# A recommender tower: one more z per layer-1 outer product on ScalarE, and a fourth batch whose inner pairs are shared with VectorE

### What is the reference?

```python
e = jnp.stack([tbl_f[ids[:, f]] for f in range(16)], axis=1)     # 2048 x 16 x 256, f32
# three layers; x = e, xk = e at first
for i in range(3):
    z = einsum('bfe,bge->bfge', x, xk).reshape(B, 256, E)        # all pairs of fields
    z = relu(einsum('bcl,oc->bol', swapaxes(z, 1, 2), Ws[i]) + bs[i][None, :, None])
    z = z.sum(-1); outs.append(z)                                # 2048 x 16
    xk = broadcast_to(z[:, :, None], (B, 16, E))
h = concatenate([concatenate(outs, 1), dense_ctx], 1)            # 2048 x 64
y = relu(relu(h @ W_top1 + b_top1) @ W_top2 + b_top2) @ W_top3
```

### Which lines change?

Two constants change. `SLICES[1]` goes from 5 to 6, so that `slice_outer` makes six z of layer 1 in batches 0 to 14 and VectorE's pieces cover ten, as layer 2 already has it. `VECTOR_INNER` goes from batches 1, 6 and 11 to 1, 4, 8 and 12: in these VectorE makes the inner pairs of quad 0, and GpSimd's pair 0 covers quad 1 alone.

```diff
-VECTOR_INNER = (1, 6, 11)
+VECTOR_INNER = (1, 4, 8, 12)
 PIECES = 2
 OP = NF // PIECES
-SLICES = {1: 5, 2: 6}
+SLICES = {1: 6, 2: 6}
```

### What does the profiler show before the change?

One profiled execution on the slowest core, in us unless ns is written; L12 is line 12 of the kernel. 1 busy time (PEld: TensorE's weight loads), 2 busy tenths in 40 slices (PEclk: granted clock), 3 DMA queues, 4 the chain that ended last, 5 costly groups with the idle time before them and its releaser, 6 DMA issues.

```text
span 579.2 us, 10832 instructions
## 1 busy us (share of the span) xinstructions
PE 476.7 (82%) x4014; PEld 194.2 (34%) x4014; DVE 544.4 (94%) x332; ACT 498.4 (86%) x1470; POOL 467.9 (81%) x354
## 2 busy tenths in 40 slices
PE   6468876688877788798979888798889888799988
PEld 6212323232332323233333323243233423234345
DVE  1695999999999999999999999999999999999995
ACT  1141598989999999999999999999989998999876
POOL 6665788888888888888888888888888888897911
PEclk9679999998999999899999999899989999989999
DMA  3352121212121212222212122122222221210000
GB/s 98 92 145 74 55 63 58 64 56 74 56 64 55 74 55 66 73 72 57 65 56 72 56 65 74 55 65 76 56 71 58 63 74 55 65 56 11 1 2 0
DMA packets 14334, 35.43 MB, mean 61 GB/s; under 512 B 5493, under 2 KB 5879, under 8 KB 14266
## 3 DMA queue, kind: packets, MB, share of 16 engines
q0 software_dynamic: 12288, 33.57, 20.1%
q1 hardware_dynamic: 1994, 1.17, 0.8%
HBM read 34.71 MB, written 0.01 MB: 60 GB/s over the span
## 4 chain that ended last, share of the span: by engine, by line
DVE 42%; ACT 20%; issue 13%; PE 12%; POOL 10%; another core or an unknown queue 1%; DMA 1%; ACTq 0%; DVEq 0%; POOLq 0%
DVE prod L418 34%; ACT outer L619 10%; PE z_ps L810 7%; DVE outer L466 7%; POOL x_rows L327 6%; POOL intra L341 4%; ACT outer L609 3%; ACT sq L564 3%; PE t_ps L773 2%; ACT relu L575 1%; ACT xt L556 1%; DVE intra L445 1%; DVE outer L484 1%; DMA x_rows<-in_tbl,ids_sb 1%
## 5 line engine op out<-in xcount | busy, mean ns | idle before, releaser
L418 DVE TENSOR_TENSOR prod<-t_ps,xt 128x2048 f32<-128x2048 f32 x190 | 420.5, 2278 | 13.9 <-ACT xt L556 6.8
L327 POOL DMA_INDIRECT x_rows<-in_tbl,ids_sb x256 | 248.5, 971 | 71.8 <-issue 62.5
L619 ACT ACTIVATE outer<-outer,bias_sb 128x256 f32<-128x256 f32 x487 | 241.6, 513 | 5.9 <-DVE outer L466 5.7
L810 PE MATMUL z_ps<-prod,w_sb 128*32 128x512 f32 x1520 | 191.6, 612 | 40.5 <-DVE prod L418 29.7
L341 POOL TENSOR_TENSOR intra<-xt 128x1024 f32<-128x1024 f32 (+4 forms) x90 | 205.2, 2282 | 14.0 <-PE z_ps L810 8.7
L556 ACT ACTIVATE xt<-t_ps 128x512 f32<-128x512 f32 x128 | 74.6, 600 | 41.5 <-remote 20.4
L466 DVE TENSOR_TENSOR outer<-y_ps,z_all 128x1408 f32<-128x1408 f32 (+3 forms) x66 | 99.0, 1541 | 3.5 <-ACT outer L609 2.9
L619 ACT ACTIVATION_READ_ACCUMULATOR outer<-outer,bias_sb 128x1 f32 x487 | 100.0, 205 | 0.0
L773 PE MATMUL t_ps<-ident,x_rows 128*128 128x128 f32 x512 | 81.2, 288 | 17.6 <-DMA x_rows<-in_tbl,ids_sb 7.1
L810 PEld LDWEIGHTS z_ps<-prod,w_sb 128*32 128x32 f32 x1520 | 46.2, 111 | 132.4 <-issue 101.2
L773 PEld LDWEIGHTS t_ps<-ident,x_rows 128*128 128x128 f32 x512 | 56.0, 144 | 78.8 <-issue 57.9
(11 more groups left out here) (61 smaller groups left out, 208.0 us busy)
## 6 DMA issues: line engine op xcount, KB each, us to landing
x_rows<-in_tbl,ids_sb POOLq DMA_INDIRECT x256
w_sb<-in_w SPq DMA_DIRECT2D x1, 512.0 KB
feat<-in_dense SPq DMA_DIRECT2D x1, 128.0 KB
w_sb<-in_w SPq DMA_DIRECT2D x1, 128.0 KB
ids_sb<-in_ids SPq DMA_DIRECT2D x1, 120.0 KB
ident<-in_identity SPq DMA_DIRECT2D x1, 64.0 KB, 2.1
w_sb<-in_w0t SPq DMA_DIRECT2D x1, 64.0 KB
sel_sb<-in_sel SPq DMA_DIRECT2D x1, 48.0 KB
```

Source lines behind the costliest of these rows:

```text
L327: pool.indirect_dma_start(out=x_rows[:, par, f, :], out_offset=None, in_=tables[f], in_offset=bass.IndirectOffsetOnAxis(ap=ids_sb[:, NF * ...
L418: dve.tensor_tensor(prod[:, m % PROD_RING, half, :].rearrange("p (f g s) -> p f g s", f=QF, g=QF), t_ps[:, tbank(b, q, half), :, :].unsque ...
L619: act.activation(outer[:, o // OP, o % OP, :], outer[:, o // OP, o % OP, :], ACT.Relu, bias=bias12_sb[:, layer - 1, o:o + 1], accum_out=z_ ...
L810: mm = pe.matmul(z_ps[j * GR:(j + 1) * GR, m % 2, 0:n], w0_sb[:, half, slot, :], src[:, half, j * n:(j + 1) * n], start=(slot == 0 and hal ...
```

### How long did it take before?

| | before |
|---|---|
| time, median of 3 | 578.92 us |
| profiled execution: time, span | 581.12 us, 579.2 us |
| VectorE busy | 544.4 us (94%) |
| ScalarE busy | 498.4 us (86%) |
| TensorE busy | 476.7 us (82%) |
| GpSimd busy; idle in its gathers' issue | 467.9 us (81%); 62.5 us |
| VectorE products between quads, L418 | 190 x 2278 ns |
| inner pairs of quad 0 on VectorE, L445 | 1312 + 680 + 414 ns a batch |
| inner pairs of two quads on GpSimd, L341 | 3495 + 2388 + 1292 ns |
| of one quad | 1838 + 1292 + 747 ns |

### What happened to the run time?

New time over old: 1.0188, so slower.

The changed kernel took 590.62 us (median of 8 runs, 586.98 to 592.04) against 579.33 us of the kernel before, measured beside it. The ratio is 1.0188, 95% interval 1.0163 to 1.0214: 1.9% slower. Of all twelve runs of the changed kernel on record one took 580.65 us, four 587.0 to 588.6 us and seven 590.1 to 592.0 us. Runs more than 1.5% above the fastest of their kernel count as slow; without them the median of the changed kernel is 587.50 us, 1.4% above the kernel before, and the ratios of the experiments leave out two runs of ten in the third and two of ten in the last. The execution that was profiled took 587.5 us with a span of 585.7 us against 579.2 us before, so the trace shows 6.5 us of a loss that is about 11 us in the median.

A forecast was written before the change was run, and what follows sets the result against it. The prediction took VectorE to set most batches and GpSimd, falling behind, a few. It summed -1.5 (VectorE net) - 1.5 (GpSimd's lag) + 1 (slice waits) = -2.0 us to 577.0 us, 8 in 10 between 574.5 and 580.2 us.

The forecast's parts named there:

- The sixth slice takes 0.26 us per batch from VectorE: VectorE's layer-1 pieces: a pair falls from 3.14 to 2.88 us, 3.9 us over 15 batches.
- The fourth shared batch costs VectorE about 2.4 us, a net 1.5 us less, all on its path: VectorE's inner pairs in one more batch cost about 2.4 us; with the shorter pieces, VectorE nets 1.5 us less.
- GpSimd's lag shrinks and returns 1.5 us: Shared batches: GpSimd saves about 3.3 us in the fourth; of roughly 3 us VectorE lost to its lag, 1.5 us returns.
- 1 us of new waits on slices: ScalarE gets 15 more slices, 5.8 us, against some 16 us of uneven idle time; 1 us of new waits comes back.
- The strongest way to the other side: ScalarE, 0.38 us more per ordinary batch, becomes slowest; VectorE waits for each sixth slice: about 581 us; slower by over 0.2%: 0.16.

The follow-up runs named there:

- the third: The kernel before with one more scaled copy of 256 elements on ScalarE in each batch, into columns nothing reads: 584.87 us, ratio 1.0048.
- the last: The changed kernel with VectorE's three products in batches 4, 8 and 12 cut to four columns each: 578.91 us, ratio 0.9976.

### Why was the prediction wrong?

The prediction was 577.0 us, faster by some 2 us; the kernel took 590.62 us, 1.9% slower, outside the range.

The main cause: the inner pairs that VectorE takes over were put into turns of the loop in which VectorE sets the pace without a gap. A turn is the time from the start of VectorE's first layer-1 piece in one batch to the next. With the new list of shared batches alone, five slices kept, the kernel took 586.76 us, 1.25% more than before. With four shared batches at 1, 6, 10 and 13 instead of 1, 4, 8 and 12 it took 579.97 us, level with before. With the new list alone VectorE is busy from end to end in turns 4, 8 and 12, and the three products lengthen each by 3.2 to 3.3 us; in the changed kernel these turns grew by 3.02, 2.13 and 2.19 us, with groups of 3.35, 2.47 and 2.52 us. In turns 6, 10 and 13, where ScalarE also moves two or three results of the dense layers (MLP) and VectorE without the products stands idle for 1.2 to 1.4 us, they lengthen it by 0.2 to 0.4 us. The old list had one batch of each kind: in batch 6 the products cost 0.40 us, in batch 11 they cost 2.34 us. Three turns at 3.2 to 3.3 us in their place make 7.0 us more; the medians differ by 6.4 us.

The granted TensorE clock does not explain it: its mean was 0.968 in the trace before, 0.962 in that of the changed kernel, and 0.962 as well in the kernel with batches 1, 6, 10 and 13.

Step by step:

- "The sixth slice takes 0.26 us per batch from VectorE": the size was right (2.89 us for a pair of pieces, 3.14 us before), that it lies on the path was not. With the sixth slice alone VectorE was busy for 4.5 us less and the kernel took 582.26 us, 0.4% more, while the wait on the slices rose from 2.9 to 8.6 us.
- "The fourth shared batch costs VectorE about 2.4 us, a net 1.5 us less, all on its path": this is the step that failed most. It added up VectorE's work over the whole run, as if every turn were VectorE's and a product cost the same in each. By the turns the new list cost 7.0 us. One part of that is the place, 0.2 to 0.4 us in a turn with a gap against the whole group in a turn without one. The other is the length of a group: 1.89 us undisturbed and up to 3.35 us when a product of GpSimd ran among them. The 1.31 us of the first product was itself a mean over three batches, 0.95 us undisturbed and 1.53 and 1.45 us beside a product of GpSimd. In the changed kernel four groups took 10.2 us against 6.75 us for three before; with the 4 us saved on the pieces that left VectorE's busy time where it was.
- "GpSimd's lag shrinks and returns 1.5 us": no run shows that it returned anything. GpSimd had less to do and waited 17.2 us instead of 8.7 us for TensorE to free its buffer, and the turns in which VectorE had stood idle did not become shorter in sum (turns 9 and 10 took 32.95 and 33.89 us before, 33.35 and 33.72 us with the new list alone). That one batch takes GpSimd 33.86 us was read rightly; VectorE's turns of 32.2 us stood beside it for several batches in a row, so GpSimd did not set those.
- "1 us of new waits on slices": they were 8.5 us (from 2.9 to 11.4 us). ScalarE's 16 us of idle time were not room for 5.8 us of slices: with them alone the kernel became slower. Some of its idle time comes behind VectorE's work, as the 2.83 us behind the products of batch 4 in the changed kernel, when its slices were long done.
- The strongest way to the other side, that ScalarE becomes the slowest engine and the time is about 581 us, was near what the sixth slice alone did: 582.26 us. One more copy on ScalarE with everything else as before gave 584.87 us, ratio 1.0048 with an interval of 1.0010 to 1.0085. It is the smaller part. With ScalarE relieved by 0.42 us a batch the changed kernel still took 586.89 us, 1.1% more than before.

What stays open: how much of the loss the stall behind GpSimd is. In turns 4, 8 and 12 its share is some 1.4 us of the 3.2 to 3.3 us, as the turns grew by the whole length of the groups, 3.30 to 3.35 us against 1.89 us undisturbed. But with the products of these batches moved to where GpSimd gathers they took 1.9 us, and the kernel 587.98 us, no better; turn 4 became 1.5 us shorter and turn 5 1.2 us longer. That move also delays two units for TensorE. In the kernel with batches 1, 6, 10 and 13 the stall is gone together with the bad turns.

### What carries over to other kernels?

Where several engines need nearly the same time in a loop, make the balance for each turn of the loop and not for the whole run: find the turns in which the engine that is to take work stands idle, here those with more MLP moves on ScalarE, and put the work there. Idle time of an engine counts as room only if the data of what it is to do then are ready. Before work is moved between VectorE and GpSimd, look at what the other one runs at that moment.

### What did the runs show of the hardware?

VectorE's products with both operands in SBUF can be held up by GpSimd's: three products of 1536 elements in all took 1.89 us while GpSimd gathered and 3.35 us when a GpSimd product of 1.27 us lay among them, while the products between quads, with one operand in PSUM, kept their mean (2278 ns before, 2280 ns after). The Trainium skill states this in "SBUF — State Buffer", section "Who interferes with whom": a VectorE instruction with two SBUF inputs contends with a GpSimd instruction that reads SBUF, and whichever issues second blocks until the first is done. That the two contend, the traces bear out: in batch 4 GpSimd's product ran from 184.96 to 186.23 us, and VectorE's group ended at 186.52 us. Which of them blocks does not agree by the recorded starts. In batch 4 of the kernel with the new list alone VectorE's first product began at 184.48 us and GpSimd's at 184.76 us, and yet it was VectorE's that took 2.41 us instead of 0.95 us, while GpSimd's took 1.31 us, near its mean of 1.29 us.

The gathers beside such products also came out longer: in the trace of the changed kernel six of the 256 took 1.36 to 1.60 us, each of them beside products of VectorE with both operands in SBUF, against a mean of 971 ns and at most 1.12 us for any other.
